# A new order for the list of steps that interleaves four stages of a vision tower

## The edit

The list is replaced by another one with the same steps. Each step does what it did; where it stands in the list, and with that the order of the steps on each engine and the order in which PSUM banks are handed out, is new.

```diff
@@ -115,22 +115,21 @@
 
 
 SLOT_ORDER = """
- A conv 0, M ft 0, M ft 1, B scale 0, B z 0, A regroup 0, C z3t 0, C z3t 1, A conv 1, M w1 0 0, M w1 0 1,
- M low 0, A regroup 1, B zt 0, A conv 2, M w1 0 2, C z3t 2, A conv 3, C z3t 3, B zt 1, A regroup 2, M w1 0 3,
- M w1 1 0, A filters 0 0, B scale 1, M w2 0 0, B logits 0, A filters 1 0, A filters 0 1, B zt 2,
- A filters 1 1, M w1 1 1, A filters 0 2, M low 1, B logits 1, A filters 1 2, A filters 0 3, M w2 0 1,
- M low 2, M w1 1 2, M w2 0 2, B zt 3, A filters 1 3, A patches 0, M w1 1 3, M w2 0 3, M ft 2, M stats3 0,
- B logits 2, A regroup 3, A regroup 4, A patches 1, A patches 2, M w1 2 0, B logits 3, A patches 3, B z 1,
- M w2 1 0, A regroup 5, M low 3, M w1 2 1, A regroup 6, A involve 0, C ffn 0, B kmax, M w2 1 1, M w1 2 2,
- M w2 1 2, M w1 2 3, M low 4, M w2 1 3, M ft 3, A patches 4, M stats3 1, A regroup 7, A patches 5,
- A involve 1, A patches 6, B kshift, A patches 7, A stats0 0, M w1 3 0, A stats0 1, A prepare, M w2 2 0,
- C ffn 1, B pool, M w1 3 1, M w2 2 1, B mix, M low 5, M w1 3 2, B mixt, M w2 2 2, M low 6, M w1 3 3,
- M w2 2 3, M low 7, M norm3 0, A involve 2, A load, A norm0 0, B qt 0, M w2 3 0, M stats3 2, M w2 3 1,
- B qt 1, M w2 3 2, M w2 3 3, M stats3 3, M split3 0, M norm3 1, A involve 3, C ffn 2, A stats0 2, B attend 0,
- B stats2 0, B attend 1, C ffn 3, C ffn 4, B stats2 1, B fx 0, B attend 2, 
- C ffn 5, B stats2 2, A stats0 3, B attend 3, C ffn 6, B stats2 3, C ffn 7, 
- C ffn 8, C ffn 9, B norm2 0, C out 0, C out 1, B experts, M split3 1, B fx 1, B norm2 1,
- B split2 0, A norm0 1, C out 2, C out 3, B split2 1
+  A conv 0, M ft 0, M ft 1, B z 0, C z3t 0, A conv 1, B z 1, A conv 2, M w1 0 0, B scale 0, M w1 0 1, C z3t 1,
+  C z3t 2, A conv 3, B zt 0, M low 0, A regroup 0, M w1 0 2, M norm3 0, M w1 0 3, A regroup 1, A norm0 0,
+  B logits 0, A filters 0 0, A patches 0, M ft 2, M w2 0 0, A filters 1 0, A regroup 2, M low 1, M w1 1 0,
+  A patches 1, B zt 1, A filters 0 1, M w1 1 1, C z3t 3, A filters 1 1, M w2 0 1, B scale 1, B logits 1, M w2 0 2,
+  M w2 0 3, A filters 0 2, M w1 1 2, A filters 1 2, M low 2, B zt 2, M w1 1 3, B logits 2, M w1 2 0, A filters 0 3,
+  A regroup 3, A filters 1 3, B zt 3, B logits 3, M stats3 0, M low 3, C ffn 0, M w2 1 0, M w2 1 1, A patches 2,
+  M w1 2 1, M w2 1 2, A prepare, A regroup 4, B kmax, M w2 1 3, M w1 2 2, A regroup 5, M stats3 1, A patches 3,
+  A regroup 6, A involve 0, M ft 3, A involve 1, A patches 4, M norm3 1, M low 4, A stats0 0, A patches 5,
+  M w1 2 3, M w1 3 0, B kshift, M w1 3 1, A stats0 1, A patches 6, C ffn 1, A regroup 7, M w2 2 0, A patches 7,
+  B pool, M w1 3 2, M w2 2 1, A load, M low 5, M w1 3 3, B fx 0, M w2 2 2, A involve 2, M low 6, B norm2 0,
+  M w2 2 3, M w2 3 0, B mix, M stats3 2, B fx 1, M w2 3 1, M low 7, B mixt, M w2 3 2, M w2 3 3, A involve 3,
+  B norm2 1, B qt 0, A norm0 1, A stats0 2, M stats3 3, B attend 0, C ffn 2, B attend 1, B stats2 0, C ffn 3,
+  B stats2 1, C ffn 4, B qt 1, C ffn 5, B attend 2, C ffn 6, B stats2 2, M split3 0, B attend 3, C ffn 7,
+  B experts, B stats2 3, C ffn 8, C ffn 9, A stats0 3, C out 0, M split3 1, C out 1, C out 2, C out 3, B split2 0,
+  B split2 1
 """
```

## What the kernel has to compute

```python
def tok(x):                                   # stage A
    y = relu(bn(einsum('oc,bchw->bohw', conv1_w, x) + conv1_b))
    wdyn = einsum('ok,bkhw->bohw', conv2_w, y) + conv2_b
    return einsum('bckhw,bkhw->bchw', unfold3x3(x), wdyn).reshape(b, h * w, c)

def attn(x):                                  # x is already normalised once
    xm = layernorm(x) @ Wx + bx               # stage B, 8 heads of 32
    q, k, v = softmax(xm @ Wq, -1), softmax(xm @ Wk, -2), xm @ Wv
    fx = (q @ (k.T @ v)) @ Wo + bo + x
    return gelu(layernorm(fx) @ W1 + b1) @ W2 + b2 + fx      # stage M

def ffn(x):                                   # stage C, 64 rows to each routed expert
    h = relu(x @ Wi.T + bi)
    for l in range(2):
        h = relu(h @ Ws[l].T + bs[l] + h @ Wr[l, e].T + br[l, e] + h)
    return h @ Wo.T + bo

h = tok(x)
h = h + attn(norm(h))
h = h + ffn(norm(h))
```

## Baseline

| what | value |
|---|---|
| median of 3 runs | 952.62 us (948.31 to 957.27) |
| the profiled execution | 949.72 us, span 947.9 us |
| mean granted TensorE clock | 0.852 |
| TensorE busy | 783.0 us (83%) |
| VectorE busy | 606.4 us (64%) |
| GpSimd busy | 593.8 us (63%) |
| ScalarE busy | 459.0 us (48%) |
| share of the chain that ended last | PE 54%, DVE 14%, POOL 14%, ACT 7%, issue 6%, DMA 3% |

### One profiled run, no edit

One profiled execution on the slowest core, in us unless ns is written; L12 is line 12 of the kernel. 1 busy time (PEld: TensorE's weight loads), 2 busy tenths in 40 slices (PEclk: granted clock), 3 DMA queues, 4 the chain that ended last, 5 costly groups with the idle time before them and its releaser, 6 DMA issues.

```text
span 947.9 us, 17624 instructions
## 1 busy us (share of the span) xinstructions
PE 783.0 (83%) x6201; PEld 519.5 (55%) x6201; DVE 606.4 (64%) x1462; ACT 459.0 (48%) x656; POOL 593.8 (63%) x698
## 2 busy tenths in 40 slices
PE   2847852888469999999989999999999977996987
PEld 0533741476247655773767476646665745464435
DVE  6545762897379737884699548963997478457011
ACT  1202410673058543666267627762686356646551
POOL 0056259439993999099936995599659974844300
PEclk9956876897589787979699969996999788979996
DMA  5231305030002111030203020302000200020131
GB/s 72 53 76 18 47 1 89 1 48 23 0 1 40 15 38 47 2 48 23 70 1 47 24 56 12 48 23 47 22 2 23 53 15 2 23 67 2 34 78 45
DMA packets 60585, 31.73 MB, mean 33 GB/s; under 512 B 42388, under 2 KB 55380, under 8 KB 60500
## 3 DMA queue, kind: packets, MB, share of 16 engines
q1 hardware_dynamic: 60500, 30.60, 17.4%
HBM read 20.09 MB, written 10.50 MB: 32 GB/s over the span
## 4 chain that ended last, share of the span: by engine, by line
PE 54%; DVE 14%; POOL 14%; ACT 7%; issue 6%; DMA 3%; SPq 2%; ACTq 0%; DVEq 0%; POOLq 0%
PE psum L1160 7%; PE psum L1148 5%; PE psum L1153 5%; POOL st L487 4%; PE psum L1046 3%; PE psum L1004 3%; PE psum L1133 3%; PE psum L1029 3%; PE psum L992 3%; PE psum L983 3%; PE psum L1063 2%; PE psum L1096 2%; PE psum L1103 2%; PE psum L1119 2%; PE psum L1012 2%
## 5 line engine op out<-in xcount | busy, mean ns | idle before, releaser
L478 POOL TENSOR_TENSOR st<-bn 128x16 f32<-128x16 f32 x48 | 18.2, 380 | 239.6 <-DVE bn L800 239.6
L487 POOL TENSOR_TENSOR st<-st,neg_half 128x16 f32<-128x16 f32 x48 | 139.8, 2913 | 3.8
L921 DVE TENSOR_TENSOR h<-psum,h 128x512 f32<-128x512 f32 x32 | 22.1, 689 | 147.1 <-PE psum L1160 147.1
L595 ACT ACTIVATE gelu<-psum,b_col 128x512 f32<-128x512 f32 x128 | 86.1, 685 | 56.1 <-PE psum L1120 55.6
L901 DVE TENSOR_TENSOR ge_lo<-gelu,ge_hi 128x1024 f16<-128x1024 f32 x64 | 88.1, 1376 | 16.2 <-ACT ge_hi L600 15.6
L1160 PEld LDWEIGHTS psum<-fo_w,wide 128*128 128x128 f32 x512 | 86.8, 264 | 9.9 <-issue 9.9
L1160 PE MATMUL psum<-fo_w,wide 128*128 128x64 f32 x512 | 92.2, 355 | 0.0
L581 ACT ACTIVATE sp<-z 128x1024 f16<-128x1024 f32 x16 | 16.7, 1052 | 124.0 <-POOL z L526 84.7
L1148 PE MATMUL psum<-hid_a,ew 128*128 128x512 f32 x128 | 70.1, 630 | 7.4 <-ACT wide L614 6.7
L800 DVE BATCH_NORM_STATS2 bn<-h 128x6 f32<-128x64 f32 x512 | 69.8, 208 | 7.6 <-ACT h L554 7.3
L1103 PE MATMUL psum<-ident,sp 128*128 128x128 f16 x512 | 46.8, 261 | 32.6 <-DVE sp L881 30.9
(11 more groups left out here) (206 smaller groups left out, 2061.1 us busy)
## 6 DMA issues: line engine op xcount, KB each, us to landing
xpad<-in_x SPq DMA_DIRECT2D x16, 528.0 KB, 8.1
ew<-expert_w SPq DMA_DIRECT2D x64, 129.0 KB, 2.0
out<-h SPq DMA_DIRECT2D x64, 128.0 KB, 2.3
expert_w<-sp SPq DMA_DIRECT2D x2, 1024.0 KB, 11.0
consts<-in_constants SPq DMA_DIRECT2D x1, 230.0 KB
h<-in_L_attn_W SPq DMA_DIRECT2D x1, 128.0 KB
gelu<-in_L_ffn_Ws SPq DMA_DIRECT2D x2, 64.0 KB, 5.3
normed<-in_L_tok_conv_w SPq DMA_DIRECT2D x6, 0.6 KB
```

Source lines behind the costliest of these rows:

```text
L487: link(pool.tensor_tensor(s[:, 7, :], s[:, 6, :], neg_half[:, 0:HT], ALU.pow))
L595: act.activation(gelu[:, u % 2, f, :], psum[:, b, :], ACT.Gelu, bias=b1_col[:, f:f + 1]).then_inc(freed[b], 1)
```

## Forecast, written ahead of the run

The prediction took TensorE as busy nearly throughout a full slot of about 98.5 us, with VectorE filling the first half. It summed 952.6 - 24.6 + 10.4 + 4 = 942.4 us and predicted 942 us, range 922 to 966.

## Timing with the edit

Slower: a run takes 4.0% more time than it did.

The new list takes 986.24 us as the median of four runs (982.05 to 993.4) against 953.76 us for the kernel before (four runs now, 948.31 to 957.27); the ratio is 1.0396 with a 95% interval of 1.0294 to 1.0497. The two medians alone differ by 32.5 us, a ratio of 1.034, which lies inside that interval. The kernel became slower by 3 to 4%.

The account below looks back on a forecast made before the run.

Parts of the forecast that it names:

- GpSimd's sequence is the same in both lists, so the norms move nothing: GpSimd's order of z, norm and fx steps: unchanged, only order within an engine counts, so the "early" norms move nothing themselves.
- VectorE being full: First half of a full slot: VectorE is busy for 9.76 us of the 10 from 473.7.
- regroup 0, regroup 1 and low 0 come behind conv 3, so the wait for y goes: TensorE's first filters: they wait up to 1.9 us for VectorE's last conv 3 part; all 7.6 us for y go.
- The gains at lg, zn and z: TensorE's attention waits: with more steps between and attend 2, 3 spread, 6.6 us for lg and half of 20.8 go.
- the 24.6 us in the sum: TensorE's waits expected to go: 7.6 us for y, 6.6 us for lg, half of the 20.8 us for zn and z.
- Steps right behind their eviction: zt 3 before logits 3, qt 0 before attend 0: each waits about 0.65 us, over 8 images a 10.4 us loss.
- The mean clock of 0.852 stays: TensorE over the whole run: most gaps are small, so the mean granted clock of 0.852 is expected to stay.
- prepare early, charged 4 us: At the start: prepare ahead of patches 3 puts its work after the statistics, mostly overlapping the next load; 4 us loss.
- The prediction's way to a slower kernel: First image's norm delays slot 1 by 15 us, VectorE gives back only 5 us: near 962 us; slower by over 1%: 0.26.

## Afterwards

### Why the prediction was wrong

The forecast was 942 us, a gain of 1.2%; the kernel took 986 us, a loss of 4%.

**The main cause.** Three short VectorE steps come a few microseconds later in the new list, behind conv 2 and conv 3: scale 0 (the end of a layer norm), regroup 0 (the copy that TensorE's step patches 0 reads) and low 0 (the low half of a split number). There they run at the same time as z, GpSimd's four steps of another layer norm. Both engines read and write SBUF then and hold each other up: in one full slot scale 0 takes 2.77 us and low 0 2.63 us, where each took 1.23 us before, and the regroups that follow take 2.37 us together, where without z they take 0.67 us. So VectorE reaches its first eviction of a filter result from PSUM 19 to 20 us behind the slot's begin instead of 15 to 17.5, TensorE stands still for 3.3 to 3.5 us at patches 0, and its clock then runs at 0.50 for about 6.5 us. That slot grew from 98.6 to 104.5 us.

Two experiments show it. With z held back until those VectorE steps were done, and every order as in the new list, the steps took their short times again, the first filter eviction came at 14.6 to 15.0 us, slots 4 to 6 took 299.2 us instead of 314.6 (298.6 before) and the kernel 961.57 us, ratio 1.0132. With z left alone but scale 0 and regroup 0 moved back to the beginning of the slot, as in the old list, and regroup 1 moved behind the first filters, the kernel took 951.26 us, ratio 1.0014 to the kernel before.

It is the place of the collision that counts, not its amount. The old list had collisions as well (VectorE's busy time was 606.4 us before and 601.5 after), but of the time that z cost scale 0, low 0 and the regroups, only 0.7 to 2.3 us a slot (slots 4 to 7) fell ahead of the first filter eviction; in the new list it was 4.2 to 5.1 us, with z held back nothing, with scale 0 and regroup 0 early at most 0.9 us.

By the ratios, 1.0396 and 1.0132, the collision with z is worth 0.026 of the time before, some 25 us of about 38 (the medians give 24.7 of 32.5 us). Each ratio is known to about 0.01, so this is a rough share. The rest is not settled: the intervals of the two experiments (1.0029 to 1.0235, and 0.9960 to 1.0067) overlap, and whether moving scale 0 and the regroups gains more than holding z back, by fewer other collisions or by filling idle time of VectorE, was not taken apart.

The Trainium skill's page "SBUF — State Buffer", section "Who interferes with whom", says that VectorE and GpSimd share one pair of SBUF ports as an exclusive lock, that a VectorE step with two inputs in SBUF contends with a GpSimd step that reads SBUF, and that the one that comes second fully blocks. The trace agrees: low 0, with two SBUF inputs, took 2.63 us beside z and 1.23 us alone, while the conv evictions, with one input in PSUM, stayed at 0.69 us beside z. The rule for two inputs doesn't cover the regroups, copies with a single input in SBUF; they were held up all the same, 2.08 us for one against 0.38 us.

**"GpSimd's sequence is the same in both lists, so the norms move nothing."** The order was read rightly, but what the prediction drew from it, that only the order within an engine counts, was the failing step: it moved VectorE's steps at an unchanged price. An engine's own order says nothing about what the other engines do in the meantime. VectorE's SBUF steps were moved into the time of an unmoved z, and cost 4.2 to 5.1 us more in each of slots 4 to 7, ahead of the first filter eviction. A sign of it stood in the trace before: the 10 us in which VectorE was busy for 9.76 us, and which the prediction read as VectorE being full, hold a regroup of 2.09 us and a scale of 2.32 us beside z, against 0.40 and 1.23 us elsewhere in that slot.

**"regroup 0, regroup 1 and low 0 come behind conv 3, so the wait for y goes."** These are VectorE steps that stood ahead of its last part of conv 3, and TensorE's first filters waited for that part, the last of y. That wait did go, from 7.6 to 1.5 us, though another wait for y, at TensorE's conv steps, grew from 2.4 to 10.0 us; 7.8 us of it came once, in slot 3, and it stands also in the run with scale 0 and regroup 0 early (11.6 us), which lost nothing. But the move was counted as a pure gain. Patches 0 now stood right behind filters 0 0 and needed regroup 0; the wait for what the regroups write, which the sum lacked, was 18.7 us in all. The collision stretched it, and the clock then made it dearer: the four matmuls of patches 0 took 1.10 us, and 0.62 us in the kernel before, where the clock was 1.00.

**The gains at lg, zn and z.** TensorE's waits for these three tiles of the attention were to fall by 6.6 us and by half of 20.8 us. Measured: lg fell by 3.9 us, zn by 2.9 us, and the waits for z from 11.1 to 4.7 us. With y that is about 19 us of the 24.6 in the sum. This term was nearly right in size and lost among the new waits.

**Steps right behind their eviction.** In the new list TensorE's transposes zt 3 and qt 0 stand right before logits 3 and attend 0, which need their results out of PSUM. This was charged 10.4 us; the waits came to 16.3 us, since zt 2 and others wait too. With zt 2, zt 3 and qt 0 pulled apart from their users the waits fell to 6.8 us, but slots 4 to 6 stayed at about 104 us, and the ratio, 1.0237 (1.0142 to 1.0333), is not clear of the new list's. They are not the cause of the longer full slots. For the rest of the kernel they may be worth a part: two of four runs took 965.37 and 970.3 us, and the first of these gained 9.4 us ahead of slot 4.

**"The mean clock of 0.852 stays."** The mean hardly moved (0.845 in the profiled run), and that hid two things. In each full slot the clock fell in the place where the pause was: with z held back, slots 4 to 6 had 9.2 us less idle time of TensorE and also 6.2 us less busy time for the same matmuls, at 0.90 instead of 0.87. And in slot 1, where images are still filling the pipeline, the clock was 0.65 instead of 0.74, and the same matmuls took 6.4 us longer.

**prepare early, charged 4 us.** The step that makes the weights ready stands earlier in the first slot. In slot 1 the matmuls of conv 0 began at 72.3 us instead of 76.4, so 4.1 us were gained there and not lost; yet conv 0 of slot 4 came 13.0 us later. With z held back 8.0 us of these remained, with scale 0 and regroup 0 early 6.9 us. The prediction's way to a slower kernel, a first norm that delays slot 1 by 15 us, isn't it either: z of the first image began 6.5 us later (84.8 us instead of 78.3), but with two attention steps, mix and mixt, moved early it began at 84.6 us and slot 1 took only 72.2 us, at a clock of 0.77. What lowers the clock of slot 1 in the new list stays open, and the new places of prepare and experts were not put back by themselves.

### What to carry to other kernels

When a step is moved on one engine, look at what the other engines do in the microseconds where it lands, above all VectorE and GpSimd on SBUF; a step that takes 2.6 us in one row and 1.2 us in the others, with no idle time before it, is the sign. Such steps matter where another engine is about to need what stands behind them; elsewhere they may cost nothing. A pause of TensorE is paid twice when its clock falls behind it: the slot with the pause of 3.3 us took 104.5 us, and 98.5 us in the run with z held back, with 3.6 us less idle time and 2.3 us less time for the same matmuls. And test a reading such as "TensorE waits for regroup 0" by moving that step alone: here the wait for that copy fell from 18.7 to 3.4 us, TensorE waited 9.7 us for VectorE's filter evictions instead, and the kernel still took 983.99 us. The true cause was found from slots of one and the same program that differed in when z ran.

### What the runs showed of the hardware

A VectorE step that is held up by GpSimd shows no idle time in the profile; the wait lies inside its duration (2.77 and 2.63 us for scale 0 and low 0 against 1.23 us each, 2.37 us for two copies that take 0.67 us together without z). GpSimd pays too: z's steps took 1.90 us, and 2.76 us where VectorE was ahead. Which of the two loses changes from slot to slot with their phase: in the run with the attention steps mix and mixt moved early, low 0 took 2.9 us in slot 4, where z began 9.8 us behind conv 0, and 1.2 us in slots 5 and 6, where z began at 14.4 and 13.5 us; the copy of regroup 1 behind it then took 2.08 us.
